# One long transfer in place of two for the turned probabilities of each head

## The diff under test

The high and the low rows of a head get adjacent places in one buffer of 24 blocks, and so do the turned blocks. For heads 0 to 13 one transfer of 24 blocks takes the place of two of 12. It waits for the rows of both parts, and has one semaphore for each row buffer, on which ScalarE, VectorE, GpSimd and TensorE wait. Head 14 keeps its two transfers of 8 blocks, with semaphores of their own.

```diff
@@ -1244,13 +1244,13 @@
         ROWS = BLOCKS * P
         probs = L.o[:, NOWN * H * RKV + 2 * ROWS:NOWN * H * RKV + 4 * ROWS].rearrange("p (h n) -> p h n", h=2)
         in_xn = L.xn[:, NOWN:TPB, :].rearrange("p t d -> p (t d)").bitcast(F16).rearrange(
-            "p (a k n) -> p a k n", a=2, n=P)
-        p_hi, p_lo = ([*(sb(f"{n}{i}", [P, BLOCKS, P], F16) for i in range(PT - 1)), in_xn[:, a, :, :]]
-                      for a, n in enumerate(("p_hi", "p_lo")))
+            "p (k n) -> p k n", n=P)
+        p_both = [*(sb(f"p{i}", [P, 2 * BLOCKS, P], F16) for i in range(PT - 1)), in_xn]
+        p_hi, p_lo = ([p[:, a * BLOCKS:(a + 1) * BLOCKS, :] for p in p_both] for a in range(2))
         KO = H * RKV // P
         o = L.o[:, 0:NOWN * H * RKV].rearrange("p (t n) -> p t n", t=NOWN)
-        rows_hi, rows_lo = (L.o[:, n:n + ROWS].bitcast(F16).rearrange("p (h k) -> p h k", h=2)
-                            for n in (NOWN * H * RKV, NOWN * H * RKV + ROWS))
+        rows_both = L.o[:, NOWN * H * RKV:NOWN * H * RKV + 2 * ROWS].bitcast(F16).rearrange("p (h k) -> p h k", h=2)
+        rows_hi, rows_lo = (rows_both[:, :, a * ROWS:(a + 1) * ROWS] for a in range(2))
         ot_hi = sb("ot_hi", [P, NOWN, KO, P], F32R)
         ot_lo = sb("ot_lo", [P, NOWN, KO, P], F32R)
 
@@ -1270,7 +1270,8 @@
         half_min_done = sem("half_min_done")
         pt_done, p_hi_done, p_lo_done = sem("pt_done"), sem("p_hi_done"), sem("p_lo_done")
         rows_hi_done, rows_lo_done = ([sem(f"rows_{n}{i}_done") for i in range(NOWN)] for n in ("hi", "lo"))
-        hi_turned, lo_turned = ([sem(f"{n}{i}_turned") for i in range(2)] for n in ("hi", "lo"))
+        turned = [sem(f"rows{i}_turned") for i in range(2)]
+        last_turned = [sem(f"last_{n}_turned") for n in ("hi", "lo")]
         pv_done, r_sum_done, o_kept, ones_set = (sem(n) for n in ("pv_done", "r_sum_done", "o_kept", "ones_set"))
         ot_done, ot_hi_done, ot_lo_done, y_done, x_added = (sem(n) for n in (
             "ot_done", "ot_hi_done", "ot_lo_done", "y_done", "x_added"))
@@ -1306,6 +1307,7 @@
         columns = lambda i: slice(first_block[i] * P, (first_block[i] + len(groups_of[i]) * PER) * P)
 
         LAST = H - 1
+        BY_PE = LAST - 1
         turns = lambda h: 16 * (h // 2 + 1)
 
 
@@ -1315,7 +1317,6 @@
         rows_counted = lambda heads: sum(len(rows_parts(h)) for h in range(heads))
 
 
-        BY_PE = LAST - 1
         turned_to = lambda h, g: pt_b[g] if h == LAST else kept_pt_b
         counted = lambda h, g: h - BY_PE + 1 + (g if h == LAST else 0)
 
@@ -1332,13 +1333,17 @@
             for h in range(LAST):
                 if h >= PT:
                     sp.wait_ge(pv_done, NOWN * (h - PT + 1))
-                for rows, turned, rows_done, signal in ((rows_hi, p_hi, rows_hi_done, hi_turned),
-                                                        (rows_lo, p_lo, rows_lo_done, lo_turned)):
-                    sp.wait_ge(rows_done[1], rows_counted(h + 1))
-                    if h < BY_PE:
-                        sp.wait_ge(rows_done[0], h + 1)
-                    n = BLOCKS if h < BY_PE else TPB
-                    sp.dma_start_transpose(turned[h % PT][:, 0:n, :], rows[:, h % 2, 0:n * P]).then_inc(signal[h % 2], 16)
+                if h < BY_PE:
+                    sp.wait_ge(rows_lo_done[1], rows_counted(h + 1))
+                    sp.wait_ge(rows_lo_done[0], h + 1)
+                    sp.dma_start_transpose(p_both[h % PT][:, :, :], rows_both[:, h % 2, :]).then_inc(turned[h % 2], 16)
+                else:
+                    sp.wait_ge(rows_hi_done[1], rows_counted(h + 1))
+                    sp.dma_start_transpose(p_hi[h % PT][:, 0:TPB, :], rows_hi[:, h % 2, 0:TPB * P]
+                                           ).then_inc(last_turned[0], 16)
+                    sp.wait_ge(rows_lo_done[1], rows_counted(h + 1))
+                    sp.dma_start_transpose(p_lo[h % PT][:, 0:TPB, :], rows_lo[:, h % 2, 0:TPB * P]
+                                           ).then_inc(last_turned[1], 16)
             own_ffn.sync(sp)
 
         def gpsimd(pool):
@@ -1384,7 +1389,7 @@
 
                 pool.wait_ge(rows_hi_done[0], h + 1)
                 if h >= 2:
-                    pool.wait_ge(lo_turned[h % 2], turns(h - 2))
+                    pool.wait_ge(turned[h % 2], turns(h - 2))
                 nc.gpsimd.tensor_tensor(rows_lo[:, h % 2, columns(0)], probs[:, h % 2, columns(0)],
                                         rows_hi[:, h % 2, columns(0)], ALU.subtract).then_inc(rows_lo_done[0], 1)
 
@@ -1472,7 +1477,7 @@
             def probs_rows_lo(h):
 
                 if h >= 2:
-                    dve.wait_ge(lo_turned[h % 2], turns(h - 2))
+                    dve.wait_ge(turned[h % 2], turns(h - 2))
                 elif h == 0:
                     dve.wait_ge(absorbed.m_products, absorbed.NG - 1)
                 for n, part in enumerate(rows_parts(h)):
@@ -1636,7 +1641,7 @@
                 if h == 0:
                     act.wait_ge(absorbed.m_products, absorbed.NG - 1)
                 if h >= 2:
-                    act.wait_ge(hi_turned[h % 2], turns(h - 2))
+                    act.wait_ge(turned[h % 2], turns(h - 2))
                 if i == 0:
                     nc.scalar.activation(rows_hi[:, h % 2, columns(0)], probs[:, h % 2, columns(0)], ACT.Copy
                                          ).then_inc(rows_hi_done[0], 1)
@@ -1792,10 +1797,12 @@
                 last = len(groups_of[i]) * PER - 1
                 if h == LAST:
                     pe.wait_ge(p_lo_done, counted(LAST, GROUPS - 1))
-                if i == 1 and h < LAST and 0 in terms:
-                    pe.wait_ge(hi_turned[h % 2], turns(h))
-                if i == 1 and h < LAST and 2 in terms:
-                    pe.wait_ge(lo_turned[h % 2], turns(h))
+                if i == 1 and h < BY_PE:
+                    pe.wait_ge(turned[h % 2], turns(h))
+                if i == 1 and h == BY_PE and 0 in terms:
+                    pe.wait_ge(last_turned[0], 16)
+                if i == 1 and h == BY_PE and 2 in terms:
+                    pe.wait_ge(last_turned[1], 16)
                 for k in range(last + 1):
                     if k % PER == 0 and (h == LAST or i == 0 and h >= BY_PE):
                         pe.wait_ge(p_lo_done, counted(h, groups_of[i][k // PER]))
```

## The program it belongs to

```python
scores = jnp.einsum('bhqd,bhkd->bhqk', q, k) * attn_scale
causal = jnp.tril(jnp.ones((s, s), dtype=bool))
scores = jnp.where(causal[None, None], scores, -jnp.inf)
probs = jax.nn.softmax(scores, axis=-1)
out = jnp.einsum('bhqk,bhkd->bhqd', probs, v)
out = out.transpose(0, 2, 1, 3).reshape(b, s, h * d_v)
return out @ w_proj
```

## The kernel as it stood

| | |
|---|---|
| time, median of 3 runs | 217.78 us (217.74 to 218.03) |
| time of the profiled execution | 217.53 us |
| its span, slowest core | 215.8 us (cores 213.6 to 215.8) |
| TensorE busy | 204.4 us, 95% |
| VectorE, ScalarE, GpSimd busy | 150.9, 128.9, 95.3 us |
| granted TensorE clock, mean | 0.995 |
| loop of heads | about 130 to 188 us of the span |

### One profiled run, no edit

How to read it: one execution, slowest core, us unless ns; L and a number is a source line. 1 busy time by engine, 2 the same in 40 slices (tenths; PEclk the granted TensorE clock), 3 DMA queues, 4 the chain that set the end, 5 groups by cost and what they waited for, 6 DMA issues and landing times.

```text
span 215.8 us, 4693 instructions; the slowest of 8 cores (213.6 to 215.8 us)
## 1 busy us (share of the span) xinstructions
PE 204.4 (95%) x1731; PEld 177.6 (82%) x1731; DVE 150.9 (70%) x400; ACT 128.9 (60%) x245; POOL 95.3 (44%) x151
## 2 busy tenths in 40 slices
PE   6799999888999999999999999999999999999894
PEld 6689988777788988879787777798798896999893
DVE  2476321896677545766969988999899999966453
ACT  2436755545533342225467669989889998744651
POOL 4156599354001000540167568979788883000000
PEclk9999998999999999999999999999999999999999
DMA  4997993699000000000000006999999999900001
GB/s 124 242 298 191 196 217 63 206 265 308 9 0 0 0 3 0 0 0 5 0 0 0 3 0 147 232 185 170 220 204 236 186 215 217 141 15 2 0 3 49
DMA packets 69144, 23.47 MB, mean 109 GB/s; under 512 B 58752, under 2 KB 69120, under 8 KB 69120
## 3 DMA queue, kind: packets, MB, share of 16 engines
q1 hardware_dynamic: 69120, 23.16, 51.3%
HBM read 11.36 MB, written 0.26 MB: 54 GB/s over the span
## 4 chain that ended last, share of the span: by engine, by line
PE 74%; DVE 11%; DMA 6%; ACT 3%; issue 3%; SPq 1%; POOL 0%; DVEq 0%; ACTq 0%
PE pair L1041 14%; PE pair L1767 9%; PE pair L621 8%; PE one L1805 7%; PE one L1056 6%; PE pair L1177 4%; DMA w_raw<-in_wv_t 3%; DMA b_p_lo<-wide 3%; PE pair L590 3%; PE pair L1750 3%; PE pair L1716 2%; PE one L826 2%; PE one L1767 2%; PE one L1186 2%; PE pair L1873 2%
## 5 line engine op out<-in xcount | busy, mean ns | idle before, releaser
L1767 PE MATMUL pair<-b_kq 128*128 128x512 f32 x120 | 32.5, 406 | 0.5 <-DVE wide L1480 0.3
L1767 PEld LDWEIGHTS pair<-b_kq 128*128 128x128 f32 x120 | 21.1, 189 | 4.6 <-DVE b_kq L1440 0.6
L201 POOL TENSOR_TENSOR ln_var_eps<-ln_mv,eps 128x2 f32<-128x2 f32 (+3 forms) x11 | 2.3, 208 | 43.5 <-DVE ln_mv L194 43.2
L1388 POOL TENSOR_TENSOR wide<-wide 128x512 f16<-128x512 f32 x14 | 16.2, 1160 | 6.7 <-ACT wide L1641 5.3
L1480 DVE TENSOR_TENSOR wide<-pair,wide 128x1024 f16<-128x1024 f32 (+1 forms) x18 | 18.5, 1042 | 0.5 <-DMA b_p_lo<-wide 0.5
L995 ACT ACTIVATE f_gate<-pair,gate_s 128x512 f32<-128x512 f32 (+1 forms) x12 | 8.3, 690 | 16.8 <-PE pair L1041 16.8
L1041 PE MATMUL pair<-f_xt_hi,gu_hi 128*128 128x512 f32 x44 | 17.6, 400 | 0.6 <-ACT f_xt_hi L988 0.6
L1623 ACT ACTIVATE pair<-pair,b_neg_max 128x1024 f32<-128x1024 f32 x15 | 16.3, 1088 | 2.1 <-DVE b_neg_max L1461 2.1
L1041 PE MATMUL pair<-f_xt_hi,gu_lo 128*128 128x512 f32 x44 | 17.4, 396 | 0.0
L1644 ACT ACTIVATE wide<-pair 128x1024 f16<-128x1024 f32 (+1 forms) x18 | 15.6, 886 | 0.8 <-DMA b_p_hi<-wide 0.7
L937 DVE SCALAR_TENSOR_TENSOR f_hid<-pair,up_s,f_gate 128x512 f32<-128x512 f32 (+1 forms) x12 | 9.0, 749 | 9.5 <-ACT f_gate L995 9.5
(11 more groups left out here) (237 smaller groups left out, 619.3 us busy)
## 6 DMA issues: line engine op xcount, KB each, us to landing
wide<-in_w_proj SPq DMA_DIRECT2D x1, 2048.0 KB, 10.1
wide<-in_w_dq_nope_t SPq DMA_DIRECT2D x1, 1152.0 KB, 6.5
x_res<-in_x SPq DMA_DIRECT2D x3, 256.0 KB, 7.3
wide<-in_w_dq_nope_t SPq DMA_DIRECT2D x2, 384.0 KB, 7.9
wide<-in_gate_t SPq DMA_DIRECT2D x2, 320.0 KB, 5.8
wide<-in_up_t SPq DMA_DIRECT2D x2, 320.0 KB, 3.9
wide<-in_down_t SPq DMA_DIRECT2D x1, 640.0 KB, 5.3
w_dk<-in_w_dk_nope_t SPq DMA_DIRECT2D x1, 512.0 KB, 6.2
```

The costliest lines, as they stand in the source:

```text
L1388: nc.gpsimd.tensor_tensor(rows_lo[:, h % 2, columns(0)], probs[:, h % 2, columns(0)], rows_hi[:, h % 2, columns(0)], ALU.subtract).then_in ...
L1767: mm = nc.tensor.matmul(s_b[i][h % 2][:, a, :], q[:, h % 2, own], keys[:, a * CH:(a + 1) * CH], start=(n == 0), stop=(n == len(terms) - 1))
```

## A guess before measuring

TensorE paced the head loop; the change would make a closed loop of rows and transfer through two buffers the bound: 6 x 0.95 = 5.7 us, less 1 us slack, 217.8 + 4.7 = 222.5 us, 8 in 10 between 217.9 and 225.5.

## On the chip

The kernel now needs 6.3% more time.

The changed kernel takes 231.59 us (median of 5 runs, 229.82 to 232.63), against 217.84 us (217.74 to 218.07) for the kernel before: 1.0634 times as long, 95% interval 1.0598 to 1.067, or 13.75 us slower. The forecast was 222.5 us with a range up to 225.5: the direction came, the size was three times as large. Times in us are medians of all executions, while ratios leave out those in which one die of the chip ran slow, so the two need not agree in the last digit.

The account below looks back on a forecast made before the run.

Parts of the forecast that it names:

- The two delays: Head loop: joint transfer starts 1.2 us later, after GpSimd's low rows, and ScalarE awaits all of it; high rows 0.9 us late.
- The way to the other side: Queue's 1.4 us mostly fixed per instruction: joint transfer lands within 4.0 us, kernel ends at 217.2 us; chance of faster 0.13.
- The landing of 5.1 us: Joint transfer in the head loop: 3.6 us for a short one plus 1.45 us more queue work, about 5.1 us.
- the turn of the loop: From one write of a row buffer to the next: about 8.7 us in place of 7.72, six times, 5.7 us.
- The 3.5 us: Part of each buffer turn in the head loop, up to GpSimd's end of the low rows: 3.5 us.
- a slack of TensorE: TensorE takes the values three heads late and starts with some slack: 1 us taken off the loop's 5.7 us.

## Looking back

### Why the prediction had the right direction and a third of the size

**The cause.** ScalarE may not write a head's high rows before the transfer of the head two earlier has landed, since the rows have two buffers. The change made that landing later in two ways: the joint transfer starts after the low rows, and ScalarE waits for the low part too. The wait closes a loop (rows, transfer, the same buffer's rows again) that sets the pace in place of TensorE. ScalarE waited 17.2 us for transfers after 0.7 us before. With a third row buffer and the long transfers kept, the kernel took 1.0059 times the time of the kernel before (220.98 against 219.7 us), against 1.0634 for the change: that shows the loop through two buffers to be the cause of nearly all of it.

**The two delays: right.** The prediction said that the joint transfer can't start before the low rows are finished, and that ScalarE then waits for the whole of it. Tried apart with two short transfers, the late start alone cost 3.2% and the single signal alone 2.9%; together they cost 6.5%, as much as the change. Putting the data side by side cost nothing (217.2 against 217.18 us). The late start acts on more than ScalarE: with it alone TensorE waited 6.6 us and VectorE 6.2 us for transfers, which the prediction left out.

**The way to the other side: wrong.** The prediction saw a chance that the queue's time is mostly a fixed cost for each instruction, so that the long transfer lands after 4.0 us. The queue worked 3.1 to 3.3 us on most of the long transfers where the two short ones had 1.42 to 1.47 us each, and none landed before 4.5 us on any core. Nothing is saved by joining them, and nothing is lost, as far as the runs can tell: cut in two but started and awaited together, they gave the same time (1.0653 against 1.0634).

**The landing of 5.1 us: the step that failed.** The prediction took the turn of the loop as 3.5 us of rows, 0.1 us and a landing of 5.1 us, 8.7 us in place of 7.72, six times over. The 3.5 us held (3.58 us measured in one turn). Its reading of the landing was a median for one short transfer, 3.6 us, and 1.45 us more of queue, with nothing for late ones. An undisturbed long transfer landed even sooner, after 4.7 to 4.9 us. But the six landings on the chain of waits took 4.88, 6.29, 7.38, 6.32, 6.71 and 6.58 us, 6.36 us on average. The missing 1.26 us, six times, are 7.6 us. They are most of what the sum lacks: it had 5.7 us for the loop, and from the rows of head 0 to those of head 13 the profiled executions took 63.33 us after and 49.26 before, 14.1 us more. The other 0.8 us I can't place; the chain isn't six equal turns, as one piece of it goes over TensorE and the neighbouring head. The second step that failed is smaller: 1 us was taken off for a slack of TensorE, and the loss in the loop came through in full, 13.75 us in the measured time.

**Why they landed late.** Each of the nine transfers that landed after 5.3 us or more, and none of the five that landed after 4.7 to 4.9 us, flew while a block of instructions was being fetched; on all eight cores the 41 without a fetch took 4.5 to 4.9 us, and 68 of the 71 with one 5.1 to 7.4. Beside one fetch the turning transfers drop from 969 packets in a microsecond to 217 and 125 for about two. With a third of the value products left on TensorE there were 3 of the 16 KB fetches among the long transfers in place of 5 and 5 late landings in place of 9, and the stretch from the first long transfer to the last was 6.0 us shorter on the slowest core. The whole kernel hardly gained (1.0564 against 1.0634, with overlapping intervals), so the link rests on this coincidence in time and number and isn't proven by a time. The Trainium skill (Runtime: NRT & Kernel Launch, "Instruction fetch mechanics") has every sequencer fetch its instructions in blocks of 16 KiB over a DMA queue of its own. The trace agrees on the size for q8 (0.10 MB in 6 packets), while the 4 packets on q14 carried 0.03 MB, about 8 KB each. The same section calls the cost of crossing a block "mostly hidden"; that held before the change and not after it, where landings beside a fetch came up to 2.6 us later and ScalarE was waiting for them. What in the hardware stops the transfers, and whose instructions they were, the trace does not tell.

**What the rows before could have told.** The same stops were there in the kernel before: landings of 5.0 to 6.3 us beside 3.5. I used the medians (3.6 and 4.2 us), which are right for a transfer with time to spare. The high one had 1.8 us of it, and that swallowed the stops; the change used it up, and from then on a stop was paid for whenever its landing was the one waited for. Even and odd heads have a loop each but share ScalarE, which works in order, so the chain runs over whichever of the two landed late: five of its six landings were late ones, though nine of fourteen were.

### What to carry to other kernels

Before joining two transfers, ask what each of the two buys by being early and who is let go by each: the joint one starts with the last of its inputs and frees the first reader with the last of its bytes. If the buffers are reused every second step, compute the whole turn (write, wait, landing, next write) against that distance, and do it with the slow landings of the trace and not with the median, since a loop without slack pays for those that it waits for. Where the joint form is wanted, another buffer is what makes it affordable: here one more row buffer took 6.3% down to 0.6%.

### What the runs showed of the hardware that I had not expected

- Beside a fetch of instructions (one packet of 16 KB) the turning transfers of the core nearly stand still for about 2 us: 969 packets in the microsecond before, 217 and 125 in the second and third after. On eight cores all 41 transfers of 24 blocks without a fetch in flight landed after 4.5 to 4.9 us, and 68 of 71 with one after 5.1 to 7.4. Transfers of 12 blocks in the kernel before mostly landed after 3.5 to 3.7 us, and beside a 16 KB fetch mostly after 5.0 to 6.3.
- A turning transfer of 24 blocks occupies the queue as long as two of 12: 3.1 to 3.3 us for most, beside 1.42 + 1.47 us.
- With a third of the value products TensorE stood idle from 188 to 191 us, and its granted clock was 0.50 (1.2 GHz) from 190 to 196 us. In the changed kernel the emptiest 3 us there, 194 to 197, had it busy for 1.17 us, and the clock stayed at 1.00 (2.4 GHz). Less work on an engine that waits was here paid back in clock behind the loop.
